# Softmax tail on ScalarE: 1/x as Exp(-Ln(x)), with other waits and another split of the sums

## What was changed

The tail's reciprocal goes from VectorE to ScalarE as two activations, Ln and then Exp with a scale of -1, and the waits follow. The layer norm's Sqrt and reciprocal become Ln and Exp with a scale of -0.5. Of every four chunks GpSimd adds the second and no longer the last, which VectorE adds. The sync queue's wait at the head of `phase_p1` names the last user of the cosine tables in place of all VectorE work so far.

```diff
@@ -283,15 +283,15 @@
     last_zg = 0
     qtar_war = 0
     xt_evac_last = 0
+    cos_user = 0
     tp_slot_free = [0] * 8
     slab_free_q23 = [0, 0]
 
     def emit_xT_build(src_rows_ap, stage_ready_extra=None):
         nonlocal xt_evac_last
-        W("tensor", sACT, tail_free_act)
+        W("tensor", sACT, max(tail_free_act, tail_free_dve))
         W("tensor", sACT, max(spsum_free))
         W("tensor", sACT, max(qpsum_free))
-        W("tensor", sDVE, tail_free_dve)
         W("tensor", sDVE, ctx_evac_done)
         W("tensor", sDVE, max(rpsum_free))
         if p3_psum_free:
@@ -323,9 +323,10 @@
         xt_evac_last = sDVE.v
 
     def phase_p1(g):
+        nonlocal cos_user
         p3max = max(p3_psum_free.values()) if p3_psum_free else 0
         W("sync", sPE, sPE.v)
-        W("sync", sDVE, sDVE.v)
+        W("sync", sDVE, cos_user)
         W("vector", sGZ, last_zg)
         W("vector", sQ, last_zq)
         DMA("sync", sCS, cosg[:, :], cos_in[:, g * TG:(g + 1) * TG])
@@ -379,6 +380,7 @@
                                   qTar[:, jblk * TG:(jblk + 1) * TG],
                                   qraw[:, par * TG:(par + 1) * TG], t1)
             qraw_free_dve[par] = qTar_ready[jblk]
+        cos_user = sDVE.v
 
     def phase_p2(g):
         nonlocal ctx_evac_done, tail_free_dve, tail_free_act, pe_sums_prev
@@ -391,11 +393,14 @@
 
         def emit_tail2(st):
             nonlocal tail_free_dve, tail_free_act
-            W("vector", sPE, st["pe_sums"])
-            dve_recip = OP("vector", sDVE, "reciprocal", z[0:1, 1024:2048],
-                           PA[0:1, 3072:4096])
-            tail_free_dve = dve_recip
-            W("tensor", sDVE, dve_recip)
+            W("scalar", sPE, st["pe_sums"])
+            OP("scalar", sACT, "activation", z[0:1, 2048:3072],
+               PA[0:1, 3072:4096], AF.Ln)
+            W("scalar", sACT, sACT.v)
+            act_recip = OP("scalar", sACT, "activation", z[0:1, 1024:2048],
+                           z[0:1, 2048:3072], AF.Exp, 0.0, -1.0)
+            tail_free_dve = act_recip
+            W("tensor", sACT, act_recip)
             for half in range(2):
                 MM(PA[:, 3072 + half * 512:3072 + (half + 1) * 512], oner[:, :],
                    z[0:1, 1024 + half * 512:1024 + (half + 1) * 512],
@@ -463,9 +468,9 @@
                     act_e = OP("scalar", sACT, "activation", eb, scp, AF.Exp,
                                konst[:, 0:1], SCALE)
                     spsum_free[sp] = act_e
-                    if j % 4 == 3:
+                    if j % 4 == 1:
                         aeng, actr, ab, abuf = "gpsimd", sPL, 2, accg[:, :]
-                    elif j % 4 == 1:
+                    elif j % 4 == 3:
                         aeng, actr, ab, abuf = "vector", sDVE, 1, acc[:, 1024:2048]
                     else:
                         aeng, actr, ab, abuf = "vector", sDVE, 0, acc[:, 0:1024]
@@ -500,8 +505,7 @@
                 ctx_evac_done = raw_evac
                 W("tensor", sDVE, max(acc_last[0], acc_last[1]))
                 W("tensor", sPL, acc_last[2])
-                W("tensor", sDVE, tail_free_dve)
-                W("tensor", sACT, tail_free_act)
+                W("tensor", sACT, max(tail_free_dve, tail_free_act))
                 for half in range(2):
                     tail = PA[0:1, 3072 + half * 512:3072 + (half + 1) * 512]
                     MM(tail, onec[:, :], acc[:, half * 512:(half + 1) * 512],
@@ -521,8 +525,8 @@
         qtar_war = sPE.v
 
     def phase_p3(g):
-        W("tensor", sACT, max(max(spsum_free), tail_free_act))
-        W("tensor", sDVE, max(ctx_evac_done, tail_free_dve))
+        W("tensor", sACT, max(max(spsum_free), tail_free_act, tail_free_dve))
+        W("tensor", sDVE, ctx_evac_done)
         for oblk in range(16):
             par = oblk % 2
             W("sync", sPE, slab_free[par])
@@ -560,10 +564,12 @@
         dve_var = sDVE.v
         W("scalar", sDVE, dve_var)
         W("scalar", sK, k_all)
-        act_std = OP("scalar", sACT, "activation", stdv[:, :], varv[:, :], AF.Sqrt,
-                     konst[:, 1:2], 1.0 / D)
+        OP("scalar", sACT, "activation", stdv[:, :], varv[:, :], AF.Ln,
+           konst[:, 1:2], 1.0 / D)
+        W("scalar", sACT, sACT.v)
+        act_std = OP("scalar", sACT, "activation", rstd[:, :], stdv[:, :], AF.Exp,
+                     0.0, -0.5)
         W("vector", sACT, act_std)
-        OP("vector", sDVE, "reciprocal", rstd[:, :], stdv[:, :])
         W("vector", sDVE, sDVE.v)
         OP("vector", sDVE, "tensor_scalar", z[:, :], z[:, :], rstd[:, 0:1], None,
            op0=ALU.mult)
```

## The program it belongs to

```python
q = (hidden_states @ Wq.T).reshape(Bq, Sq, 32, 128).transpose(0, 2, 1, 3)
q = q * cos[None, None] + _rotate_half(q) * sin[None, None]
K = k_cache[block_table].transpose(1, 0, 2, 3).reshape(8, 4096, 128)   # V alike
scores = jnp.einsum('bhsd,bhkd->bhsk', q, K) / jnp.sqrt(128)
attn = jax.nn.softmax(scores, axis=-1)
ctx = jnp.einsum('bhsk,bhkd->bhsd', attn, V).transpose(0, 2, 1, 3).reshape(Bq, Sq, D)
x = _layernorm(x + ctx @ Wo.T)      # (x - m) / sqrt(v + 1e-5)
x = _layernorm(x + x @ w)           # w: int8 kernel, repeated to 4096 x 4096
```

## The kernel as it stood

| | before |
|---|---|
| time, median of 3 (lowest to highest) | 9684.25 us (9580.17 to 9694.68) |
| profiled execution | 9747.8 us, span 9746.3 us |
| TensorE matmul busy | 6215.4 us (64%) |
| VectorE busy | 3816.9 us (39%) |
| ScalarE busy | 2358.2 us (24%) |
| GpSimd busy | 1204.6 us (12%) |

### One profiled run, no edit

The page is one execution under the profiler, slowest core; times in us unless marked ns, Lnnn a source line. Parts: engine busy times, 40 slices in busy tenths (PEclk is TensorE's granted clock), DMA queues, the critical chain, the costliest instruction groups (busy, mean ns, idle before and its releaser), DMA issues.

```text
span 9746.3 us, 75202 instructions; the slowest of 8 cores (9539.0 to 9746.3 us)
## 1 busy us (share of the span) xinstructions
PE 6215.4 (64%) x26752; PEld 2675.3 (27%) x26752; DVE 3816.9 (39%) x3824; ACT 2358.2 (24%) x2280; POOL 1204.6 (12%) x552
## 2 busy tenths in 40 slices
PE   0000028676645776767577676875877779398889
PEld 0000013122134321224432122462322227243333
DVE  0000012776612257774225777412266661312222
ACT  0000001555500045552004555300255550000000
POOL 0000000332200012321001233100022220000000
PEclk9999999888877898888789888776777777587777
DMA  9999764000763320011332001033200002411111
GB/s 109 115 161 127 164 161 130 18 9 18 168 180 140 138 65 18 12 32 50 141 135 65 18 11 33 36 117 138 92 18 18 12 23 104 147 52 69 69 69 61
DMA packets 685629, 790.31 MB, mean 81 GB/s; under 512 B 568017, under 2 KB 634578, under 8 KB 638674
## 3 DMA queue, kind: packets, MB, share of 16 engines
q1 hardware_dynamic: 679058, 663.86, 21.9%
q0 software_dynamic: 6208, 121.64, 9.8%
HBM read 615.58 MB, written 260.05 MB: 90 GB/s over the span
## 4 chain that ended last, share of the span: by engine, by line
PE 50%; ACT 11%; DVE 10%; DMA 10%; another core or an unknown queue 8%; issue 6%; SPq 4%; POOL 0%; ACTq 0%; DVEq 0%; POOLq 0%
PE PA L181 50%; ACT ebuf L174 10%; DVE z L174 6%; SPq L167 4%; DVE acc L174 3%; DMA wqT_s<-slab 2%; DMA woT_s<-slab 2%; DMA x1b_s<-z 1%; DMA z<-x_in 1%; DVE attnb L174 1%; ACT qraw L174 1%; ACT z L174 1%; DMA slab<-vc_in,idx 1%; DVE xcar L174 1%
## 5 line engine op out<-in xcount | busy, mean ns | idle before, releaser
L174 ACT ACTIVATE ebuf<-PA,konst 128x1024 bf16<-128x1024 f32 x2048 | 2205.0, 1112 | 1174.9 <-PE PA L181 1152.2
L174 DVE TENSOR_TENSOR acc<-acc,ebuf 128x1024 f32<-128x1024 f32 x1408 | 2211.5, 1617 | 414.4 <-ACT ebuf L174 399.2
L181 PE MATMUL PA<-ebuf,kvw 128*128 128x512 bf16 x4096 | 1343.6, 412 | 558.6 <-ACT ebuf L174 538.0
L181 PE MATMUL PA<-idn,slab 128*128 128x128 bf16 x1024 | 193.7, 268 | 2062.1 <-DMA slab<-x_s 1829.1
L174 POOL TENSOR_TENSOR accg<-accg,ebuf 128x1024 f32<-128x1024 f32 x448 | 1116.6, 2492 | 2009.4 <-ACT ebuf L174 2009.4
L181 PE MATMUL PA<-qTar,kvw 128*128 128x512 bf16 x4096 | 1336.2, 413 | 0.1
L181 PE MATMUL PA<-slab,xcar 128*128 128x256 bf16 x8192 | 993.5, 290 | 110.7 <-DMA slab<-woT_s 106.6
L181 PE MATMUL PA<-kvw,xcar 128*128 128x512 bf16 x4096 | 1055.2, 430 | 5.3 <-DVE xcar L174 5.3
L181 PE MATMUL PA<-xcar,slab 128*128 128x512 bf16 x4096 | 959.6, 395 | 5.2 <-DVE xcar L174 5.2
L181 PEld LDWEIGHTS PA<-slab,xcar 128*128 128x128 bf16 x8192 | 850.0, 104 | 259.3 <-issue 116.9
L174 DVE CAST xcar<-PA 128x128 bf16<-128x128 f32 (+1 forms) x1152 | 285.4, 322 | 1508.6 <-PE PA L181 1507.7
(11 more groups left out here) (36 smaller groups left out, 1680.1 us busy)
## 6 DMA issues: line engine op xcount, KB each, us to landing
slab<-wqT_s SPq DMA_DIRECT2D x128, 1024.0 KB, 4.9
slab<-woT_s SPq DMA_DIRECT2D x64, 2048.0 KB, 7.9
wq_s<-wq_in POOLq DMA_DIRECT2D x4, 8192.0 KB, 232.3
wo_s<-wo_in POOLq DMA_DIRECT2D x4, 8192.0 KB, 228.0
wqT_s<-slab SPq DMA_DIRECT2D x32, 1024.0 KB, 7.9
kvw<-vg_s SPq DMA_DIRECT2D x32, 1024.0 KB, 5.7
woT_s<-slab SPq DMA_DIRECT2D x32, 1024.0 KB, 6.0
z<-x_in SPq DMA_DIRECT2D x16, 2048.0 KB, 8.2
```

The costliest lines, as they stand in the source:

```text
L174: getattr(e, m)(*a, **kw2).then_inc(c.h, 1))
L181: e.matmul(o, l, r, start=st, stop=sp).then_inc(c.h, 1))
```

## On the chip

The kernel now needs 6.4% less time.

The kernel after takes 9128.05 us in the median of 10 executions (9026.18 to 9406.83), the kernel before 9689.47 us (9580.17 to 9970.41). The ratio on record is 0.9358, with a 95% interval of 0.9327 to 0.9389: faster by 6.4%. The forecast was 9330 us with a range of 9180 to 9490 us.

What follows compares the result with a forecast made beforehand. It took the tail's in-order chain, held by VectorE's 6.54 us reciprocal, as the cost, with VectorE's sums the limit behind it. 288 + 64 + 5 = 357 us off 9684 gave about 9330 us, range 9180 to 9490 us.

Steps and rivals of the forecast that it cites:

- the main term: Tail of each head pair: reciprocal row taken by ScalarE as Ln and Exp, broadcast 4.5 us earlier, 64 x 4.5 = 288 us.
- the base: Whole kernel: the 9684 us from which the predicted 357 us were subtracted, giving about 9330 us.
- 4.5 us off each tail: Tail: broadcast starts near 1880.8 and not 1885.3, from 1.1 us per function and 0.2 us handover; 288 us over 64.
- Up to 1.5 us: Tail's broadcast (3.75 us): shorter idle may keep TensorE's clock up; with the pair's end counted as 1 us, 64 us.
- stay the limit: Behind the tail's broadcast: VectorE's sums, 12 in 23.05 us, remain the limit and are not removed.
- perhaps 0.5 us: End of each pair: GpSimd adding the second and VectorE the last chunk of four frees it of contention, perhaps 0.5 us.
- One table for Ln and Exp, 5 us: ScalarE's 8 table loads of 1.28 us: nearly all go if one table serves both, some 5 us on the path.
- the wait alone is worth nothing: Sync queue's changed wait: met already by the store ahead of it, so nothing gained.
- The way to slower: ScalarE: every Ln and Exp loads its own table, 241 us against 288 saved, ending near 9800 us; chance of slower 0.03.
- The rival that the 418 us of reciprocals cost by VectorE's load: VectorE's sums end earlier because VectorE is free of 418 us; an unused reciprocal would bring back all 418 us.

## Afterwards

### Why the prediction was wrong

The direction and the main term were right, and the time came out below the range (9180 to 9490 us, forecast 9330 us, measured 9128.05 us).

Main cause of the measured outcome: the tail between two head pairs (reciprocal of the row of denominators, its broadcast, its copy) holds up every engine, and it became 6.62 us shorter, 64 times on a core. With the tail alone changed the kernel went from 9425 to 9082 us on cores that ran at the highest clock; with all edits it takes 9019 against 9428 us, 409 us or 4.3%. When ScalarE was made to repeat the logarithm five times, so that the tail was about as long as before while VectorE stayed free, the kernel was back at 9433 us.

The step that failed was the base. The prediction took 357 us off the median of 9684 us, as if that were the kernel's own time. It contained stretches at a lowered clock, which it took to stay as they were. In the profile before, on its slowest core, the product with Wo took 226 us in two groups of rows and 271 us in the other two, with the same 2048 matmuls, at a granted clock of 0.99 and 0.81; the dies' clocks were 0.857 and 0.841, when the same kernel reaches 0.886. The one recorded execution before in which both dies kept that clock took 9467 us (a single core spans 9428 us in the median, but the slowest of eight sets the time), so the median of 9689 us held some 220 us of lowered clock. Executions after without a lowered die took 9052 us in the median of eight, so the median of 9128 us held some 76 us. Of the 561 us between the medians about 410 us are work and about 150 us less lowered clock.

With the saving of 409 us, 9684 us would have become 9275 us, inside the range; only with the 150 us on top did the time leave it. How many executions are lowered is in part luck. On another chip the median of the same kernel after was 9237.83 us, inside the range, because more of its executions were lowered; the kernel before took 9862.73 us there.

The sum itself was near: 357 us forecast, 409 us measured. Term by term:

- "4.5 us off each tail" from the earlier start of the broadcast: measured 4.82 us, from two activations of 1.00 and 1.05 us. Right.
- "Up to 1.5 us" from a broadcast at full clock, of which, together with the end of the pair, 1 us or 64 us in all was counted. Measured 1.80 us (3.75 to 1.95 us), in the median instruction of the tails, which alone is 115 us. This term was mis-sized: the broadcast ran at a granted clock of 0.50 (1.2 GHz) after 5.8 us of idle and at 1.00 (2.4 GHz) after 1.0 us.
- VectorE's sums "stay the limit": right. They took 40.5 us behind the tail in both kernels, and with the tail alone changed 0.6 us of the 6.6 us were lost behind them.
- The new split of the sums between VectorE and GpSimd, "perhaps 0.5 us" for each pair: 28 us in all, 0.44 us, when put back in the kernel after; nothing in the kernel before, where it delays the reciprocal by 0.6 us.
- One table for Ln and Exp, 5 us: 8 loads became 1, as forecast. The norm, its loads and the sync queue's wait together show as some 14 us in the traces, and were not separated further. That the wait alone is worth nothing was not tried.
- The way to slower, a table load for each function: it did not occur. Its 9800 us don't follow from its own numbers either, as 241 us lost against 288 us saved leave 9637 us.

The rival that the 418 us of reciprocals cost by VectorE's load doesn't stand: an unused reciprocal of 6.54 us in each tail, 418 us in all, cost 151 us, near what outlasts VectorE's own wait there, and with VectorE free of them but the tail long the gain was gone.

Open: why dies are lowered, and whether the change makes it rarer. 22 of 38 recorded dies were lowered in the kernel before and 14 of 38 after; executions free of it on both dies were 1 of 19 and 8 of 19. With the split alone changed, at a span of 9436 us and with the reciprocal still on VectorE, 4 of 5 were free; with the logarithm repeated none of 4. No single part of the change orders these counts. In all six lowered dies that were profiled, two cores show the lower level only from their first dense matmuls on and the other two only up to their last, for nearly the same length (2.39 and 2.39 ms, for one). That fits a die that is lowered while all four cores run matmuls, with two of them started later; then it is the starts that decide and not the tail. No run varied the starts, so this is not shown.

### What to carry to other kernels

Before a saving is taken off a measured time, look at the granted clock of each die and at one stretch that the change doesn't touch, group by group: where equal matmuls take 226 and 271 us, the time is no base; here the median of executions moved by some 150 us more than the work did. Ask too where in a core's span the lowered stretches lie, and whether the other cores of its die have them elsewhere. A slow operation on one partition costs by the wait it makes when all engines issue in order around it, not by its share of busy time; 418 us moved to an idle engine as 131 us gave 343 us. And a shorter wait of TensorE paid twice here: the four broadcast matmuls right behind it took 1.95 us at the higher clock and not 3.75 us. The matmuls behind the copy did not gain, at 0.55 and 0.50.

### What the runs showed of the hardware that was not expected

- Four broadcast matmuls took 3.75 us after 5.83, 5.43 and 6.43 us of TensorE idle (the kernel before, the kernel after with the logarithm repeated five times, the kernel before with the new split of the sums) and 1.95 us after 1.01 us (the kernel after, and the same with an unused reciprocal on VectorE).
- VectorE's reciprocal of one row of 1024 took 6.54 us, from PSUM and from SBUF alike, and Ln and Exp of the same row took 1.00 and 1.05 us on ScalarE.
- Two dies of one chip differed by 326 us in one execution of one program (9068 us at 0.901, 9394 us at 0.840), and the slowest core sets the time.
- On a lowered die of the kernel before, cores 0 and 1 had the lower clock (0.8125) only from 1.41 to 3.80 ms of their spans and cores 2 and 3 only from 7.22 to 9.61 ms. The other five lowered dies that were profiled have the same form.
